# Window attention with group norm on Trainium2: one TensorE loop over all units with a first turn on zeros, and the stages of a turn in another order

## What was changed

TensorE has one loop over all 64 units instead of straight code around a shorter loop. The loop lies in an outer one of two rounds: the first round does the small products of the normalisation and one turn (two steps) on zeros, the second does them on the statistics and then all units. GpSimd fills the tiles with zeros at the start, and VectorE, GpSimd and TensorE wait for that; counters of semaphores start higher by the stages done on zeros. Within a step the order is new: keys and queries of a unit together, the scores right behind the attended values, both octets of the values together, and the projection of one unit in two halves, at the end of one step and in the next. VectorE adds the residual in two halves and, instead of GpSimd, makes the last sum of the denominator (`sum_heads`). The lists of ScalarE, GpSimd and VectorE are set in another order to go with it. The matmuls ahead of the statistics' end (`keep_warm`) are other products, and fewer.

```diff
@@ -44,10 +44,16 @@
...
-    WARM_COUNT, WARM_MEAN, WARM_COEF = 24, 6, 4
+    WARM_COUNT, WARM_MEAN, WARM_COEF = 8, 2, 2
...
+    PADS = 14
...
+    LEAD = 2
+    LEAD_V, LEAD_A, LEAD_P = LEAD + 2, LEAD + 4, LEAD + 5
...
@@ -224,10 +236,21 @@
 
         @block.gpsimd
         def _(pool):
-            pool.memset(xn[:, :, :, N:], 0.0).then_inc(s_pad, 1)
-            pool.memset(keys[:, :, UTOK:], 0.0).then_inc(s_pad, 1)
+            pool.memset(xn[:, :, :, :], 0.0).then_inc(s_pad, 1)
+            pool.memset(plain(xn_high[:, :, :]), 0.0).then_inc(s_pad, 1)
+            pool.memset(plain(xn_low[:, :, :]), 0.0).then_inc(s_pad, 1)
+            pool.memset(keys[:, :, :], 0.0).then_inc(s_pad, 1)
+            pool.memset(queries[:, :, :], 0.0).then_inc(s_pad, 1)
+            pool.memset(values[:, :, :, :], 0.0).then_inc(s_pad, 1)
+            pool.memset(att[:, :, :, :], 0.0).then_inc(s_pad, 1)
+            pool.memset(att_out[:, :, :, :, :], 0.0).then_inc(s_pad, 1)
+            pool.memset(plain(w_high[:, :, :]), 0.0).then_inc(s_pad, 1)
+            pool.memset(plain(w_low[:, :, :]), 0.0).then_inc(s_pad, 1)
+            pool.memset(mv[:, :], 0.0).then_inc(s_pad, 1)
+            pool.memset(spread[:, :], 0.0).then_inc(s_pad, 1)
+            pool.memset(coef[:, :], 0.0).then_inc(s_pad, 1)
             pool.memset(minus_half[:, :], -0.5).then_inc(s_pad, 1)
-            pool.wait_ge(s_pad, 3)
+            pool.wait_ge(s_pad, PADS)
...
@@ -238,11 +261,13 @@
             for u in range(RING):
                 low_part(u)
 
+            pool.wait_ge(s_bias_ps, 1)
...
             def sum_halves(u):
...
-            def sum_heads(u):
-                pool.wait_ge(s_half, u + 1)
-
-                need(pool, s_r, u - 1)
-                pool.tensor_tensor(den[:, u % 2, :], half[:, 0, :], half[:, 1, :],
-                                   ALU.add).then_inc(s_den, 1)
...
             def normalise_attention(u):
...
@@ -271,7 +289,7 @@
                 if u >= RING:
                     low_part(u)
 
-            steps([(normalise_attention, -2), (next_low_part, 3), (sum_halves, 0), (sum_heads, 0)])
+            steps([(sum_halves, -2), (next_low_part, 1), (normalise_attention, -3)])
...
-            steps([(copy_attended, -4), (copy_second_k, 0), (copy_second_v, -3), (copy_first_k, 1),
-                   (next_high_part, 2), (copy_first_q, 1), (exp, -1), (copy_second_q, 1),
-                   (copy_first_v, -2), (normalise, -1)])
+            steps([(copy_first_k, 0), (copy_first_q, 0), (copy_second_q, 0), (copy_second_k, 0),
+                   (normalise, -2), (next_high_part, 2), (copy_attended, -4), (exp, -1),
+                   (copy_first_v, -2), (copy_second_v, -2)])
...
             def keep_warm(matmuls):
 
                 for _ in range(matmuls):
-                    pe.matmul(ps_odd[:, 0:TOK], xn_high[:, 0, 0:C], xn_high[:, 0, 0:TOK],
-                              start=True, stop=True)
-
-            pe.wait_ge(s_xh, 1)
...
-            pe.wait_ge(s_bn, STRIPS)
-            keep_warm(WARM_MEAN)
-
...
+            def normalisation():
+                pe.wait_ge(s_warm, 1).then_inc(s_warm, -1)
+                keep_warm(WARM_COUNT)
+                pe.wait_ge(s_warm, 1).then_inc(s_warm, -1)
+                keep_warm(WARM_MEAN)
+
+                pe.wait_ge(s_mean, 1).then_inc(s_mean, -1)
+                pe.matmul(ps_s[:, 0, GCOL:GCOL + 1], group[:, :], mv[:, 0:1], start=True,
...
+                mm.then_inc(s_bias_ps, 1)
+                pe.wait_ge(s_wl, 1).then_inc(s_wl, -1)
...
-
             def first_k(u):
                 pe.wait_ge(s_low, 1).then_inc(s_low, -1)
-                if u > 0:
-                    pe.wait_ge(s_even, 1).then_inc(s_even, -1)
+                pe.wait_ge(s_v_copied[0], 1).then_inc(s_v_copied[0], -1)
                 three_passes(ps_even, 1, u, 0).then_inc(s_k_ps, 1)
 
             def first_q(u):
-                if u > 0:
-                    pe.wait_ge(s_odd, 1).then_inc(s_odd, -1)
+                pe.wait_ge(s_v_copied[1], 1).then_inc(s_v_copied[1], -1)
                 three_passes(ps_odd, 0, u, 0).then_inc(s_q_ps, 1)
 
             def second_q(u):
-                pe.wait_ge(s_even, 1).then_inc(s_even, -1)
+                pe.wait_ge(s_k_copied[0], 1).then_inc(s_k_copied[0], -1)
                 three_passes(ps_even, 0, u, 1).then_inc(s_q_ps, 1)
 
             def second_k(u):
-                pe.wait_ge(s_odd, 1).then_inc(s_odd, -1)
+                pe.wait_ge(s_q_copied[0], 1).then_inc(s_q_copied[0], -1)
                 three_passes(ps_odd, 1, u, 1).then_inc(s_k_ps, 1)
 
             def first_v(u):
                 pe.wait_ge(s_xn, 1).then_inc(s_xn, -1)
-                if u != NUNIT - 3:
-                    pe.wait_ge(s_odd, 1).then_inc(s_odd, -1)
-                project_v(u, 0, ps_odd).then_inc(s_v_ps, 1)
+                project_v(u, 0, ps_even).then_inc(s_v_ps, 1)
 
             def second_v(u):
-                if u < NUNIT - 3:
-                    pe.wait_ge(s_even, 1).then_inc(s_even, -1)
-                project_v(u, 1, ps_even).then_inc(s_v_ps, 1)
+                project_v(u, 1, ps_odd).then_inc(s_v_ps, 1)
...
             def scores(u):
-
-
-                if u == NUNIT - 1:
-                    pe.wait_ge(s_odd, 1).then_inc(s_odd, -1)
-                if u > 0:
-                    pe.wait_ge(s_free, 1).then_inc(s_free, -1)
+                pe.wait_ge(s_q_copied[1], 1).then_inc(s_q_copied[1], -1)
+                pe.wait_ge(s_k_copied[1], 1).then_inc(s_k_copied[1], -1)
+                pe.wait_ge(s_free, 1).then_inc(s_free, -1)
...
             def attend(u):
...
                 pe.wait_ge(s_att, 1).then_inc(s_att, -1)
-                if u > 0:
-                    pe.wait_ge(s_res, 1).then_inc(s_res, -1)
+                pe.wait_ge(s_res, 2).then_inc(s_res, -2)
...
-            def project(u):
+            def project(u, o):
+                tokens = att_out[:, u % RING, :, :, :].rearrange("p a j n -> p (a j n)")
+                pe.matmul(ps_o[:, o, 0:TOK], w_proj[:, :], tokens[:, o * TOK:(o + 1) * TOK],
+                          start=True, stop=True).then_inc(s_p[o], 1)
+
+            def project_first(u):
                 pe.wait_ge(s_o, 1).then_inc(s_o, -1)
-                tokens = att_out[:, u % RING, :, :, :].rearrange("p a j n -> p (a j n)")
-                for o in range(2):
-                    mm = pe.matmul(ps_o[:, o, 0:TOK], w_proj[:, :],
-                                   tokens[:, o * TOK:(o + 1) * TOK], start=True, stop=True)
-                mm.then_inc(s_p, 1)
+                project(u, 0)
+
+            def project_second(u):
+                project(u, 1)
 
             def step(t):
-                for stage, offset in ((attend, -4), (second_v, -3), (second_k, 0), (project, -4),
-                                      (first_k, 1), (first_q, 1), (scores, 0), (second_q, 1),
-                                      (first_v, -2)):
-                    if 0 <= t + offset < NUNIT:
-                        stage(t + offset)
-
-
-
-            FULL = 5
-            TURNS = (NUNIT - 1 - FULL) // 2
-            for t in range(-1, FULL):
-                step(t)
-            with pe.Fori(0, TURNS):
-                step(FULL)
-                step(FULL + 1)
-            for t in range(FULL + 2 * TURNS, NUNIT + 4):
-                step(t)
+                first_k(t)
...
+            pe.wait_ge(s_w, 48)
...
+            def given(semaphore, count):
+                pe.wait_ge(s_pad, PADS).then_inc(semaphore, count)
+
+            given(s_low, LEAD)
+            given(s_xn, LEAD_V)
...
+            given(s_shift, 1)
+            given(s_wl, 1)
+
...
+            with pe.Fori(0, 2) as round_:
+                normalisation()
+                with pe.Fori(0, round_ * (NUNIT // 2 - 1) + 1):
+                    step(0)
+                    step(1)
+
+
+            project_second(NUNIT - 5)
+            attend(NUNIT - 4)
+            values_copied()
+            first_v(NUNIT - 2)
+            second_v(NUNIT - 2)
+            project_first(NUNIT - 4)
+            project_second(NUNIT - 4)
+            attend(NUNIT - 3)
...
+            project_second(NUNIT - 2)
+            values_copied()
+            attend(NUNIT - 1)
+            project_first(NUNIT - 1)
+            project_second(NUNIT - 1)
...
         @block.vector
         def _(dve):
-            dve.wait_ge(s_pad, 3)
+            dve.wait_ge(s_pad, PADS)
...
@@ -583,17 +643,31 @@
                 if u < NUNIT - 1:
                     dve.wait_ge(s_sub, u + 1).then_inc(s_free, 1)
 
+            def sum_heads(u):
+                dve.wait_ge(s_half, u + 1)
+
+                need(dve, s_r, u - 1)
+                dve.tensor_tensor(den[:, u % 2, :], half[:, 0, :], half[:, 1, :],
+                                  ALU.add).then_inc(s_den, 1)
+
             def reciprocal(u):
 
                 dve.wait_ge(s_den, u + 1)
```

(122 more changed lines are left out.)

63 lines of the change are left out of this document (33 added, 30 removed).

## The program it belongs to

```python
def _gn(v, G=32, eps=1e-5):
    g = v.reshape(B, G, C // G, H, W)
    m = jnp.mean(g, axis=(2, 3, 4), keepdims=True)
    s = jnp.var(g, axis=(2, 3, 4), keepdims=True)
    return ((g - m) / jnp.sqrt(s + eps)).reshape(v.shape)

def _L0_conv_ref(x, w_qkv, w_proj):              # x here is _gn(x)
    xw = windows of 7 x 7                        # (windows, C, 7, 7), N = 49
    qkv = jnp.einsum('bcxy,oc->boxy', xw, w_qkv)
    q, k, v = split into 3, each (windows, N, 4 heads, 32)
    scores = jnp.einsum('bnhd,bmhd->bnmh', q, k) * 32 ** -0.5
    attn = jax.nn.softmax(scores, axis=-1)       # the last axis is the head
    out = jnp.einsum('bnmh,bmhd->bnhd', attn, v)
    out = back to (B, C, H, W)
    return jnp.einsum('bchw,oc->bohw', out, w_proj)

x = x + _L0_conv_ref(_gn(x), w_qkv, w_proj)
```

## Baseline

| what | before |
|---|---|
| median of 3 runs | 676.04 us (674.96 to 676.57) |
| the profiled execution | 675.85 us |
| span of its slowest core | 674.0 us (cores: 668.8 to 674.0) |
| busy: TensorE matmul (PE) | 572.5 us, 85% |
| busy: TensorE weight load (PEld) | 483.8 us, 72% |
| busy: GpSimd (POOL) | 530.0 us, 79% |
| busy: VectorE (DVE) | 511.5 us, 76% |
| busy: ScalarE (ACT) | 449.5 us, 67% |

### Profiler output for the unedited kernel

The page is one execution under the profiler, slowest core; times in us unless marked ns, Lnnn a source line. Parts: engine busy times, 40 slices in busy tenths (PEclk is TensorE's granted clock), DMA queues, the critical chain, the costliest instruction groups (busy, mean ns, idle before and its releaser), DMA issues. The chain is left out here.

```text
span 674.0 us, 40140 instructions; the slowest of 8 cores (668.8 to 674.0 us)
## 1 busy us (share of the span) xinstructions
PE 572.5 (85%) x18474; PEld 483.8 (72%) x18474; DVE 511.5 (76%) x398; ACT 449.5 (67%) x642; POOL 530.0 (79%) x265
## 2 busy tenths in 40 slices
PE   0000286889999999999999999999999999999995
PEld 0000275778888888888888888888888888888873
DVE  3888947467778777777777777788888877778773
ACT  0000036567888888888888888888888888888771
POOL 0001017597999999999999999999999999999893
PEclk9999978799999999999999999999999999999998
DMA  8999800010222222222222222211111111111112
GB/s 244 337 335 334 296 1 2 3 52 2 96 96 95 95 96 95 95 95 96 96 95 96 95 95 95 96 48 48 50 48 48 48 48 48 48 48 48 48 52 97
DMA packets 12565, 65.01 MB, mean 96 GB/s; under 512 B 1392, under 2 KB 2288, under 8 KB 12528
## 3 DMA queue, kind: packets, MB, share of 16 engines
q1 hardware_dynamic: 12528, 64.56, 27.4%
HBM read 38.86 MB, written 25.69 MB: 96 GB/s over the span
## 5 line engine op out<-in xcount | busy, mean ns | idle before, releaser
L266 POOL TENSOR_TENSOR att<-expd,rden 128x1568 f32<-128x1568 f32 x64 | 226.7, 3542 | 1.0 <-DVE rden L589 1.0
L234 POOL TENSOR_TENSOR xn_low<-pixels,xn_high 128x784 fp32r<-128x784 f32 x64 | 119.4, 1866 | 87.7 <-ACT xn_high L286 87.7
L589 DVE RECIPROCAL rden<-den 128x392 f32<-128x392 f32 x64 | 166.0, 2593 | 0.3
L594 DVE TENSOR_TENSOR pixels<-ps_out,pixels 128x784 f32<-128x784 f32 x64 | 62.4, 975 | 118.5 <-PE ps_out L487 118.5
L573 DVE TENSOR_REDUCE smax<-ps_scores 128x392 f32<-128x1568 f32 x64 | 110.9, 1733 | 14.6 <-PE ps_scores L458 14.6
L252 POOL TENSOR_TENSOR half<-expd 128x784 f32<-128x784 f32 x64 | 119.3, 1864 | 3.1 <-ACT expd L352 2.3
L580 DVE TENSOR_TENSOR expd<-smax,ps_scores 128x1568 f32<-128x1568 f32 x64 | 114.4, 1787 | 2.2
L458 PEld LDWEIGHTS ps_scores<-queries,keys 32*64 32x64 f32 x8192 | 91.1, 130 | 21.9 <-issue 21.9
L458 PE MATMUL ps_scores<-queries,keys 32*64 32x49 f32 x8192 | 99.3, 228 | 5.0 <-issue 3.8
L352 ACT ACTIVATE expd<-expd 128x1568 f32<-128x1568 f32 x64 | 96.5, 1508 | 0.6 <-DVE expd L580 0.6
L487 PE MATMUL ps_out<-att_out,w_proj 128*128 128x392 f32 x256 | 96.0, 498 | 1.0 <-PEq L484 1.0
(11 more groups left out here) (52 smaller groups left out, 837.2 us busy)
## 6 DMA issues: line engine op xcount, KB each, us to landing
pixels<-x SPq DMA_DIRECT2D x47, 784.0 KB, 18.6
out<-pixels SPq DMA_DIRECT2D x31, 784.0 KB, 4.1
pixels<-x SPq DMA_DIRECT2D x4, 196.0 KB, 21.7
out<-pixels SPq DMA_DIRECT2D x2, 392.0 KB, 2.7
w_qkv<-w_qkv_t SPq DMA_DIRECT2D x1, 192.0 KB, 8.2
w_proj<-w_proj_t SPq DMA_DIRECT2D x1, 64.0 KB, 8.4
group<-group_mean SPq DMA_DIRECT2D x1, 64.0 KB, 8.6
```

The lines of the kernel that those rows point to most:

```text
L234: pool.tensor_tensor(xn_low[:, u % RING, :], unit_pixels(u), plain(xn_high[:, u % RING, :]), ALU.subtract).then_inc(s_low, 1)
L266: pool.tensor_tensor(att[:, u % RING, :, :], expd[:, u % EXPS, :, :], rden[:, u % 2, :].unsqueeze(1).broadcast_to([P, NH, PN]), ALU.mult). ...
L589: dve.reciprocal(rden[:, u % 2, :], den[:, u % 2, :]).then_inc(s_r, 1)
```

## Expected

TensorE was taken to bound the loop at 8.62 us a unit. Two losses between kinds of product fewer, 0.3 us a unit over about 62 units, save 19 us: 676 - 19 = 657 us, range 645 to 674.

## On the chip

The kernel now needs 8.4% more time.

| what | before | after |
|---|---|---|
| median | 675.5 us (673.09 to 676.57, 6 runs) | 731.2 us (729.65 to 733.48, 6 runs) |
| ratio | | 1.0836, 95% interval 1.0801 to 1.0871 |
| the profiled execution | 675.85 us, span 674.0 | 730.89 us, span 729.1 |
| DVE busy on the slowest core | 511.5 us, 76% | 653.4 us, 90% |
| PE busy on the slowest core | 572.5 us, 85% | 611.2 us, 84% |

The change made the kernel 8% slower. The view of the cores shows at once that this is not one number: it gives each core's span and mean granted TensorE clock.

The account below looks back on a forecast made before the run.

Parts of the forecast that it names:

- VectorE has the room for both: VectorE, off TensorE's path: the denominator work GpSimd gives up (1.03 us) and the halved residual fit in its 1.7 us wait.
- TensorE bounded the loop: Loop, about 120 to 650 us: TensorE's products follow nearly without a hole and set the 8.62 us period per unit.
- stages of a kind coming together: TensorE's order within a unit: two losses between kinds of product fewer, 0.3 us a unit, 19 us over about 62 units.
- 0.17 us of six products: TensorE, first key product to scores: six passes take 1.25 us instead of 1.08, so about 0.17 goes at the ends.
- The rival that was feared: ScalarE's values copies last, next key product waits: 0.59 us a period, 38 us more, 695 us; chance of slower 0.12.

## Looking back

### Why the prediction was wrong

It forecast 657 us (645 to 674) and faster; measured were 731.2 us against 675.5, slower by 8%.

**The main cause.** The last sum of the softmax denominator went from GpSimd to VectorE. There it reads two operands from SBUF, and while GpSimd multiplies the exponentials by the reciprocal (3.56 us) it is held to that one's end: it takes 2.18 us instead of 0.75 us on the cores that set the time. VectorE's turn for one unit becomes 9.36 us where TensorE needs 8.42. Of the 66 us between the slowest core and a fast one of the same run (core 7, 729.1, and core 2, 663.0), 5 come before the first sum, 10 in the seven turns after it, with a lower TensorE clock (0.81), and 51 in the other 56 turns, nearly all at a clock of 1.0.

Two kernels show that the meeting costs this. With one extra VectorE instruction of 2.6 us, put in once, cores with the mean clock of a fast core took 716 to 719 us instead of about 663. With the same instruction and GpSimd's multiplication made to wait for the sum, the kernel took 667.8 us. Taking the meeting away gave 664.5 us (the sum back on GpSimd, all else of the change kept), 665.0 us (the sum on VectorE as a reduction over one operand) and 664.6 us (the wait alone). In the runs that gave these three times no core had a lower clock, and without one the changed kernel took 667 us, so they show only that nothing else of the change costs time.

**The step that failed** is the one that put the sum and the halved residual off the path, since "VectorE has the room for both". Room for the work there was: VectorE waited 1.66 us a turn, and the sum at its own 0.57 us with the residual in halves adds 0.73. The sum as a reduction takes even 0.99 us, and that kernel is fast. For a held sum there was no room: 2.18 us and the halves add 2.34. What was left out is that the two engines are not independent for this instruction. Before, VectorE had no instruction in the loop that was held by GpSimd: each kind kept its duration within 0.07 us over all units and cores. The subtraction and the residual read PSUM beside SBUF (the subtraction takes 1.79 us in both kernels), and the sum ran on GpSimd itself. The Trainium skill, SBUF — State Buffer, "Who interferes with whom", states that a VectorE instruction with two SBUF inputs contends with a GpSimd instruction that reads SBUF, and the trace agrees (2.18 us instead of 0.75). Asking this of each instruction that changes its engine would have put the collision among the rivals.

**Why it lasts.** If the sum comes second, VectorE is late; with it the residual, for which TensorE's attended values wait (0.9 us a turn on the slow core), then ScalarE's copy and exponential, then GpSimd's half sums (2.2 us waiting for the exponential), and so the multiplication starts late by as much as VectorE: the next sum meets it again. If the sum comes first, it takes 0.75 us, the turn is TensorE's 8.42 us and the order holds as well, with 0.28 us to spare. Both orders hold themselves. A single extra instruction of 2.6 us on VectorE, at the ninth of the 64 units, made cores of 663 us into cores of 716 to 719; the same delay with the multiplication forced behind the sum left 667.75 us.

**What sets it off.** On the cores that took 727 us the granted clock was 0.81 from 90 to 180 us, between TensorE's two levels (0.5 and 1.0 of 2.4 GHz), on those of 663 us it was 1.0, the upper one. From 200 us on both have 1.0, and only the order is left. Windows of core 7 and of core 2 of the changed kernel (window, length, busy us and instructions of PE, PEld, DVE, ACT, POOL, granted clock, DMA share, GB/s):

```profile
120.00:160.00 40.00, 38.99 (x1241) 34.16 (x1226) 32.93 (x20) 29.89 (x41) 29.37 (x12) 0.81 0.04 15
...
300.00:400.00 100.00, 89.72 (x3038) 78.91 (x3032) 97.78 (x64) 77.61 (x106) 76.09 (x33) 1.00 0.23 81
```

```profile
120.00:160.00 40.00, 39.30 (x1432) 34.77 (x1431) 36.52 (x25) 33.67 (x47) 34.80 (x14) 1.00 0.05 21
...
300.00:400.00 100.00, 98.38 (x3377) 86.66 (x3364) 94.66 (x73) 84.39 (x120) 89.19 (x37) 1.00 0.27 94
```

At 0.81 a turn of TensorE takes 9.51 us (from one maximum to the next, 130.48 to 139.99 on core 7) instead of 8.42. In the fourth turn VectorE has the residual ahead of the sum for the first time, and its second half waits 0.83 us for TensorE's projection. So the fourth sum is the first one late. VectorE (`den` is the sum, `pixels` the residual) and GpSimd (`att` is the multiplication) on core 7:

```profile
134.31 0.86 DVE L650 TENSOR_TENSOR den<-half 128x392 f32<-128x392 f32 x1 [0.21 <-DVE expd L640]
...
143.75 0.57 DVE L661 TENSOR_TENSOR pixels<-ps_out,pixels 128x392 f32<-128x392 f32 x1
145.15 0.57 DVE L661 TENSOR_TENSOR pixels<-ps_out,pixels 128x392 f32<-128x392 f32 x1 [0.83 <-PE ps_out L488]
145.63 3.29 DVE L650 TENSOR_TENSOR den<-half 128x392 f32<-128x392 f32 x1
```

```profile
144.94 3.57 POOL L284 TENSOR_TENSOR att<-expd,rden 128x1568 f32<-128x1568 f32 x1
```

and the fourth turn on core 2, where the second half follows the first without that wait:

```profile
135.50 1.17 DVE L661 TENSOR_TENSOR pixels<-ps_out,pixels 128x392 f32<-128x392 f32 x2
136.59 0.77 DVE L650 TENSOR_TENSOR den<-half 128x392 f32<-128x392 f32 x1
```

```profile
136.88 3.87 POOL L284 TENSOR_TENSOR att<-expd,rden 128x1568 f32<-128x1568 f32 x1
```

On core 7 the sum comes 0.69 us behind the start of the multiplication, on core 2 0.29 us ahead of it. All four slow cores show the same: a wait of 0.83 to 0.85 us, and a sum of 3.27 to 3.29 us. So do the six cores at 0.81 in the profile of the kernel with the extra instruction, well before it came (3.29 to 3.31 us); of the 14 cores at 1.0 there, here and in the changed kernel run again, none does.

The lower clock is not itself the 64 us: with the order forced, cores of the same mean clock (0.930 to 0.935) took 672 to 674 us. And it does not always come: run again, the changed kernel took 667 us in three runs, 1.2% less than before, and 730 us in two in which one pair of cores had the lower mean clock. Why a pair of cores gets the lower clock in one run and not in another stays open.

**What was right.** On the fast cores TensorE bounded the loop, as the prediction said, and its turn fell from 8.62 to 8.42 us. The prediction put the gain down to stages of a kind coming together, 0.3 us a unit and 19 us in all. That was too much: 0.20 us over 64 units is 13 us, and the kernel with the sum back on GpSimd gained 674.9 - 664.5 = 10.4 us. The estimate took 0.17 us of six products for a loss at their ends. Of this 0.08 lie between the first two, which start 0.26 us apart and not 0.18; in the changed kernel they start 0.48 us apart (403.45 and 403.93), so part of the gain may be lost again there. Which part of the new order saves the 0.20 us was not tested. The rival that was feared, each turn longer by one of the values copies that now stand last in ScalarE's list (695 us), did not come: on the fast core TensorE is busy for 98.4 of 100 us.

### What to carry to other kernels

Before an instruction moves to another engine, ask what it reads and what the neighbour on the other engine does at that moment, not only whether the engine has room; a one-operand form (here a reduction, 0.99 us instead of 0.57 but not held) or an operand in PSUM can be the better one. Where two engines exclude each other, fix the order with a wait on the engine that has room: without the wait the changed kernel took 667 or 730 us from run to run; with it 665 us, and 668 us even behind a delay that without it cost over 50 us. A stretched duration hides in the busy time, so compare the mean of each instruction between cores and kernels, and look at the spans of all cores before anything else.

### What the runs showed of the hardware that was not expected

- An instruction held by another engine counts as busy: the sum of 0.57 us shows 2.18 us in the middle of the loop and up to 3.87 us at its end, with no wait beside it that accounts for the hold.
- A pipeline over five engines can have two lasting rhythms (8.42 and 9.36 us a turn) for one program, and a disturbance of 2.6 us moves a core from the fast one to the slow one for the remaining 500 us. The same disturbance did not move slow cores back.
- The granted clock had a stretch of 0.81 on pairs of cores from the start of the loop, in some runs and not in others, for about 100 us, while TensorE was busy (39.0 of 40 us) and other pairs of the same die stood at 1.0. In the run with the extra instruction, cores 2 and 3 had it later, from 200 to 350 us, after TensorE had waited 2.7 us.
